# A decoder layer: the quantisation of activations moved from VectorE to GpSimd and ScalarE

**Profiler page.** How to read it: one execution, slowest core, us unless ns; L and a number is a source line. 1 busy time by engine, 2 the same in 40 slices (tenths; PEclk the granted TensorE clock), 3 DMA queues, 4 the chain that set the end, 5 groups by cost and what they waited for, 6 DMA issues and landing times.

```text
span 230.0 us, 4318 instructions; the slowest of 8 cores (227.6 to 230.0 us)
## 1 busy us (share of the span) xinstructions
PE 188.9 (82%) x1700; PEld 156.7 (68%) x1700; DVE 150.1 (65%) x311; ACT 110.1 (48%) x225; POOL 87.4 (38%) x98
## 2 busy tenths in 40 slices
PE   0779949999999999999354923497898999999993
PEld 0767638987778777766244702366898999899971
DVE  0784794999779444536579997877366565656053
ACT  2165988146346667776380343012656367435020
POOL 2492004469320811102298181002949554245000
PEclk9999995699999999999955785558999999999998
DMA  6859940000099200006996000004000006300002
GB/s 157 234 115 231 294 92 1 3 6 1 6 282 279 97 3 3 3 3 208 323 314 194 1 0 0 0 3 152 37 3 0 0 3 233 146 3 0 0 0 91
DMA packets 5159, 20.24 MB, mean 88 GB/s; under 512 B 1324, under 2 KB 1900, under 8 KB 3380
## 3 DMA queue, kind: packets, MB, share of 16 engines
q1 hardware_dynamic: 4996, 19.92, 29.1%
q10 hardware_dynamic: 144, 0.07, 0.1%
HBM read 18.05 MB, written 0.52 MB: 81 GB/s over the span
## 4 chain that ended last, share of the span: by engine, by line
PE 60%; DVE 21%; ACT 6%; DMA 6%; issue 4%; POOL 2%; SPq 0%; DVEq 0%; POOLq 0%; ACTq 0%
PE banks L669 9%; PE banks L670 9%; PE banks L671 9%; PE banks L759 8%; PE banks L724 6%; PE banks L744 5%; DMA wqkv_raw<-wqkv 4%; PE banks L721 3%; ACT qst L526 3%; PE banks L742 2%; DMA qst<-qst 2%; DVE xn L977 1%; PE banks L933 1%; DVE xn L1131 1%; DVE tmp_w L1131 1%
## 5 line engine op out<-in xcount | busy, mean ns | idle before, releaser
L487 POOL TENSOR_TENSOR low<-raw,high 128x512 fp32r<-128x512 f32 x22 | 30.1, 1391 | 47.6 <-ACT high L608 47.5
L542 ACT ACTIVATE probs<-banks 128x512 f32<-128x512 f32 x40 | 22.9, 596 | 20.1 <-PE banks L744 17.1
L1015 DVE TENSOR_REDUCE negm<-banks 128x1 f32<-128x384 f32 (+3 forms) x44 | 25.4, 634 | 3.5 <-PE banks L724 3.3
L669 PE MATMUL banks<-xT_h,high 128*128 128x256 f32 x88 | 25.1, 285 | 0.0
L670 PE MATMUL banks<-xT_l,high 128*128 128x256 f32 x88 | 24.8, 282 | 0.0
L671 PE MATMUL banks<-xT_h,low 128*128 128x256 f32 x88 | 24.7, 281 | 0.0
L853 PE MATMUL banks<-ident_bf 128*128 128x128 bf16 x197 | 17.6, 265 | 6.6 <-ACT mask_r L499 6.6
L853 PEld LDWEIGHTS banks<-ident_bf 128*128 128x128 bf16 x197 | 16.6, 124 | 7.6 <-DMA cst<-consts 6.6
L724 PE MATMUL banks<-kst,qst 97*128 97x128 f32 (+3 forms) x64 | 20.2, 401 | 0.0
L608 ACT ACTIVATE high<-raw 128x512 fp32r<-128x512 f32 (+1 forms) x33 | 19.0, 641 | 0.1
L721 PE MATMUL banks<-mask_r 128*128 128x128 f32 (+2 forms) x44 | 14.1, 321 | 3.7 <-DMA qst<-qst 3.7
(11 more groups left out here) (211 smaller groups left out, 480.9 us busy)
## 6 DMA issues: line engine op xcount, KB each, us to landing
raw<-ffn SPq DMA_DIRECT2D x11, 1060.0 KB, 10.8
wqkv_raw<-wqkv SPq DMA_DIRECT2D x2, 576.0 KB, 9.8
x<-x SPq DMA_DIRECT2D x2, 512.0 KB, 6.6
wo_raw<-wo SPq DMA_DIRECT2D x1, 1024.0 KB, 10.3
w_raw<-w SPq DMA_DIRECT2D x1, 1024.0 KB, 7.2
qst<-qst SPq DMA_DIRECT2D x3, 256.0 KB, 8.7
ga_raw<-ga SPq DMA_DIRECT2D x1, 512.0 KB
d_raw<-d SPq DMA_DIRECT2D x1, 512.0 KB, 8.8
```

Source lines behind the costliest of these rows:

```text
L487: pool.tensor_tensor(low[i][:, a:b], raw[i][:, a:b], high[i][:, a:b].bitcast(F32), ALU.subtract).then_inc(lo_ready, 1)
L542: act.activation(probs[:, (n - 1) % PROBS, :, :], bank("scores", qt, u).rearrange("p (h q) -> p h q", q=P), ACT.Exp, scale=SCALE).then_inc ...
L669: pe.matmul(to, w_hi, m_hi, start=start, stop=False, skip_group_check=True)
L1015: dve.tensor_reduce(negm[:, qt, h0:h0 + heads], bank("max", qt, u)[:, 0:heads * n].rearrange("p (h n) -> p h n", n=n), AX.X, ALU.max, nega ...
```

**Old kernel.**

| | before |
|---|---|
| median of 3 runs | 232.48 us (232.19 to 248.75) |
| profiled execution | 231.8 us, span of its slowest core 230.0 us |
| busy over the span | TensorE 82%, VectorE 65%, ScalarE 48%, GpSimd 38% |
| 112 to 158 us | the two quantised products |
| granted TensorE clock, 118 to 127 us | 0.50 of full speed |

**Computes.**

```
def _smooth_quant_linear(x, w):
    amax_x = jnp.max(jnp.abs(x), axis=0)
    amax_w = jnp.max(jnp.abs(w), axis=0)
    s = jnp.sqrt(jnp.maximum(amax_x, EPS) / jnp.maximum(amax_w, EPS))
    s = jnp.maximum(s, EPS)
    xs = x / s
    ws = w * s
    x_scale = jnp.maximum(jnp.max(jnp.abs(xs), axis=-1, keepdims=True), EPS) / QMAX
    w_scale = jnp.maximum(jnp.max(jnp.abs(ws), axis=-1, keepdims=True), EPS) / QMAX
    x_q = jnp.clip(jnp.round(xs / x_scale), -QMAX, QMAX)
    w_q = jnp.clip(jnp.round(ws / w_scale), -QMAX, QMAX)
    return x_q @ w_q.T * x_scale * w_scale.T

h = _smooth_quant_linear(xe, guw)
gate, up = jnp.split(h, 2, axis=-1)
a = jax.nn.silu(gate) * up
return _smooth_quant_linear(a, dw)
```

**Change tried.**

`rowmax` becomes two steps: one for the activations (i = 0), one for the weights (i = 1), and `q_rows` likewise. ScalarE copies the activations' inverse row scales from PSUM to `q_row`. The new step `quantise_x` then has GpSimd multiply one tile by `q_row`, and ScalarE apply the column scale and add the rounding constant, then subtract it. `quantise` on VectorE keeps only the weights. `gated_a` works on two token tiles in one instruction. `dqT` has a place of its own in memory. The list of steps is rearranged: between `s_cols.0` and the first product only `split.1` is left ahead of the quantisation, `split.2` comes after `quantise_x.0.3`, `split.3` after `s_cols.1`, and the `fill` steps are placed and numbered anew. The core of the diff:

```diff
+            def quantise_x(n, k):
+
+                src, tmp, _ = x_side(n)
+                tokens = product_of(n)[3]
+                pool.wait_ge(*((xnT_ready, TT), (aT_ready, TT // 2))[n])
+                pool.wait_ge(row_copied, n + 1)
+                pool.tensor_tensor(tmp[:, k, 0:tokens], src[:, k, :], q_row[:, 0:tokens], ALU.mult).then_inc(x_rows, 1)
...
+            def q_rows(n, i):
+                if i:
+                    return
+                tokens = product_of(n)[3]
+                act.wait_ge(q_rows_ps, 3 * n + 1)
+                if n:
+                    act.wait_ge(x_rows, KT)
+                act.activation(q_row[:, 0:tokens], bank("q_rows", n, i)[:, 0:tokens], ACT.Copy).then_inc(row_copied, 1)
+
+            def quantise_x(n, k):
+
+                _, tmp, dst = x_side(n)
+                tokens, m = product_of(n)[3], KT * n + k + 1
+                act.wait_ge(consts_ready, 8)
+                act.wait_ge(x_rows, m)
+                act.activation(tmp[:, k, 0:tokens], tmp[:, k, 0:tokens], ACT.Identity, bias=magic[:, 0:1], scale=sc[:, n, 3, k:k + 1])\
+                   .then_inc(x_cols, 1)
+                act.wait_ge(x_cols, m)
+                act.activation(dst[:, k, 0:tokens], tmp[:, k, 0:tokens], ACT.Identity, bias=magic[:, 1:2]).then_inc(x_int, 1)
...
             def quantise(n):
-                turns = [(0, 0), (0, 1), (1, 0), (1, 1)] + [(i, k) for k in range(2, nk) for i in range(2)]
...
-                    dve.scalar_tensor_tensor(tmp[:, k, 0:cols], src[:, k, :], sc[:, n, 3 - i, k:k + 1], ps[i][:, 0:cols], ALU.mult, ALU.mult)\
-                       .then_inc(done[0], 1)
+                    dve.scalar_tensor_tensor(tmp[:, k, :], src[:, k, :], sc[:, n, 2, k:k + 1], ps, ALU.mult, ALU.mult).then_inc(done[0], 1)
...
-                    dve.tensor_scalar(dst[:, k, 0:cols], tmp[:, k, 0:cols], MAGIC, MAGIC, ALU.add, ALU.subtract).then_inc(done, 1)
+                    dve.tensor_scalar(dst[:, k, :], tmp[:, k, :], MAGIC, MAGIC, ALU.add, ALU.subtract).then_inc(w_int, 1)
...
             def gated_a(t0):
-                for tt in (t0, t0 + 1):
-                    dve.wait_ge(th_ready, tt + 1)
-                    dve.scalar_tensor_tensor(th[:, tt, :], th[:, tt, :], 1.0, hid[:, tt, 0:INNER], ALU.add, ALU.mult).then_inc(gate_ready, 1)
...
+                tiles = slice(t0, t0 + 2)
+                dve.wait_ge(th_ready, t0 + 2)
+                dve.scalar_tensor_tensor(th[:, tiles, :], th[:, tiles, :], 1.0, hid[:, tiles, 0:INNER], ALU.add, ALU.mult).then_inc(gate_ready, 1)
...
-s_cols.0 load.4 turned2.3 load.5 split.1 s_rows.0 fill.9 q_rows.0 fill.15 fill.6 fill.14 split.2 w_rows.0
-product rowmax.0 quantise.0 split.3 xp turn_a.0 undo.0 undo.1 undo.2 turn_a.2 undo.3 gated_a.0 gated_a.2
+split_context.3.1 ln2_stats.3 fill.12 load.4 fill.10 ln2_norm.3 fill.23 xmax.3 fill.4 amax.0 turn2.3 s_cols.0
+split.1 fill.28 rowmax.0.0 s_rows.0 load.5 fill.3 fill.4 turned2.3 turned_d.0 fill.18 fill.10 q_rows.0.0
+fill.14 turned_d.2 quantise_x.0.0 rowmax.0.1 quantise_x.0.1 xp quantise_x.0.2 quantise.0 fill.6 fill.8
+q_rows.0.1 w_rows.0 product quantise_x.0.3 split.2 undo.0 undo.1 turn_a.0 undo.2 fill.10 undo.3 gated_a.0
```

More of the change, by code:

```diff
@@ L78 @@
 scores.1.7 values.1.5 scores.2.0 values.1.6 ln2_norm.0 sums.1.1 values.1.7 scores.2.1 max.3.9 scores.2.2
[L79 to L87, removed]
@@ L88 @@
-scores.3.13 values.3.11 scores.3.14 values.3.12 scores.3.15 values.3.13 load.1 values.3.14 turned2.2
-values.3.15 split_context.3.0 turn_d.0 sums.3.1 context.3.1 turn_d.2 split_context.3.1 out.3 dmax_of.0 load.2
-dmax_of.2 wmax fill.4 fill.5 fill.19 ln2_stats.3 ln2_norm.3 xmax.3 load.3 turned_d.0 turn2.3 turned_d.2 amax.0
-s_cols.0 load.4 turned2.3 load.5 split.1 s_rows.0 fill.9 q_rows.0 fill.15 fill.6 fill.14 split.2 w_rows.0
-product rowmax.0 quantise.0 split.3 xp turn_a.0 undo.0 undo.1 undo.2 turn_a.2 undo.3 gated_a.0 gated_a.2
@@ L93 @@
[L93 to L97, removed]
@@ L98 @@
-down.7 split.10 main.9 main.10 hidden.8 low.9 hidden.9 down.8 low.10 hidden.10 yd down.9 down.10 rank.0 rank.1
-store.1
+max.3.10 max.3.12 scores.2.3 max.3.8 max.3.11 turn2.0 xmax.0 split_small values.2.0 scores.2.4 context.1.1
+max.3.13 turned2.0 max.3.14 values.2.1 values.2.2 scores.2.5 scores.2.6 max.3.15 scores.2.7 values.2.3
+split_context.1.1 values.2.4 rows.3 ln2_stats.1 values.2.5 scores.2.8 out.1 scores.2.9 scores.2.10 sums.2.0
+values.2.6 values.2.7 values.2.8 values.2.9 values.2.10 ln2_norm.1 context.2.0 scores.2.11 scores.3.0 turn2.1
@@ new lines @@
+xmax.1 scores.3.1 scores.3.2 scores.3.3 split_context.2.0 sums.2.1 context.2.1 turned2.1 turn_w.0 values.2.11
+values.3.0 split_context.2.1 values.3.1 values.3.2 scores.3.4 scores.3.5 scores.3.6 turned_w.0 out.2 wmax_of.0
+scores.3.7 scores.3.8 ln2_stats.2 turn_w.1 values.3.3 values.3.4 values.3.5 wmax_of.1 turn_w.2 wmax_of.2
+turned_w.1 turn_w.3 scores.3.9 turned_w.2 values.3.6 turned_w.3 wmax_of.3 values.3.7 values.3.8 scores.3.10
+scores.3.11 turn2.2 scores.3.12 ln2_norm.2 scores.3.13 scores.3.14 xmax.2 scores.3.15 values.3.9 values.3.10
@@ new lines @@
+values.3.11 load.1 load.2 values.3.12 values.3.13 values.3.14 sums.3.0 values.3.15 context.3.0 turn_d.0
+split_context.3.0 turned2.2 turn_d.2 sums.3.1 context.3.1 out.3 dmax_of.0 dmax_of.2 wmax load.3
+split_context.3.1 ln2_stats.3 fill.12 load.4 fill.10 ln2_norm.3 fill.23 xmax.3 fill.4 amax.0 turn2.3 s_cols.0
+split.1 fill.28 rowmax.0.0 s_rows.0 load.5 fill.3 fill.4 turned2.3 turned_d.0 fill.18 fill.10 q_rows.0.0
+fill.14 turned_d.2 quantise_x.0.0 rowmax.0.1 quantise_x.0.1 xp quantise_x.0.2 quantise.0 fill.6 fill.8
@@ new lines @@
+q_rows.0.1 w_rows.0 product quantise_x.0.3 split.2 undo.0 undo.1 turn_a.0 undo.2 fill.10 undo.3 gated_a.0
+turn_a.2 fill.4 gated_a.2 fill.6 turned_a.0 turned_a.2 amax.1 s_cols.1 split.3 rowmax.1.0 s_rows.1 fill.6
+q_rows.1.0 quantise_x.1.0 quantise_x.1.1 q_rows.1.1 w_rows.1 product2 fill.25 rowmax.1.1 fill.14 quantise.1
+undo2 fill.5 ln3_stats.0 ln3_stats.1 fill.7 ln3_norm.0 ln3_norm.1 turn3.0 fill.10 turn3.1 fill.15 split.4
+low_in router main.0 logits main.1 load.6 main.2 split.5 split.6 route w_turn y main.3 low.0 hidden.0 low.1
@@ L100 @@
+hidden.1 low.2 low.3 main.4 main.5 low.4 hidden.2 split.7 hidden.3 down.0 hidden.4 down.1 split.8 load.9
+down.2 load.10 low.5 main.6 hidden.5 store.0 low.6 hidden.6 down.3 down.4 main.7 down.5 low.7 split.9 main.8
+down.6 low.8 hidden.7 down.7 split.10 main.9 main.10 hidden.8 low.9 hidden.9 down.8 low.10 hidden.10 yd down.9
+down.10 rank.0 rank.1 store.1
 """.split()]
@@ L107 @@
 RINGS = ((PROJECTING, (0, 1, 2, 3, 4, 5)), (ATTENDING, (0, 1, 2, 3, 4)), (SIDE, (5,)), (LATER, (0, 1, 2, 3)), (("product",), (4, 5, 6, 7)))
-BANKS_OF = {"s_rows": 2, "q_rows": 2, "product": TT, "product2": JT}
+BANKS_OF = {"s_rows": 2, "product": TT, "product2": JT}
 def banks_of_steps():
@@ L184, in program @@
         ones, half = sb("ones", [P, HD]), sb("half", [P, 2, KT])
-        ln_eps = sb("ln_eps", [P, 1])
+        ln_eps, magic = sb("ln_eps", [P, 1]), sb("magic", [P, 2])
         bq_sb, bkv_sb, bo_bc = sb("bq_sb", [P, KT]), sb("bkv_sb", [2 * HD, 1]), sb("bo_bc", [P, D])
@@ L213, in program @@
         d_raw, dT = second.take("d_raw", [P, TT, INNER]), second.take("dT", [P, IT, T])
+        q_row = second.take("q_row", [P, T])
         inner = Region(shared, 4 * 8192)
@@ L217, in program @@
         aT, tmp_a = inner.take("aT", [P, IT, TO]), inner.take("tmp_a", [P, IT, TO])
-        tmp_d = inner.take("tmp_d", [P, IT, T])
+        tmp_d, dqT = inner.take("tmp_d", [P, IT, T]), inner.take("dqT", [P, IT, T], BF16)
         third = Region(shared, 44 * 1024)
@@ L251, in program @@
         wrow, xp = ints.take("wrow", [P, 2, D]), ints.take("xp", [P, JT, D])
-        aqT, dqT = sb("aqT", [P, IT, TO], BF16, at=second.at), sb("dqT", [P, IT, T], BF16, at=second.at + 1024)
+        aqT = sb("aqT", [P, IT, TO], BF16, at=second.at)
         banks = ctx.enter_context(nc.psum_tensor("banks", [P, 8, T], F32))
@@ L293, in program @@
         qp_ps, qp_ready, x_int, w_int, scaled = sig("qp_ps"), sig("qp_ready"), sig("x_int"), sig("w_int"), sig("scaled")
+        row_copied, x_rows, x_cols = sig("row_copied"), sig("x_rows"), sig("x_cols")
         h_ps, hid_ready, th_ready, gate_ready, a_ready, abs_ready = (sig("h_ps"), sig("hid_ready"), sig("th_ready"), sig("gate_ready"),
@@ L317, in norm_count, with x_side @@
             return TT * i + tt + 1
+        def x_side(n):
+            return ((xnT, aT)[n], (tmp_x, tmp_a)[n], (xqT, aqT)[n])
         def product_of(n):
@@ L428, in _ @@
             for n, (dst, value) in enumerate(((ones[:, :], 1.0), (half[:, 0, :], 0.5), (half[:, 1, :], -0.5), (ln_eps[:, :], LN_EPS),
+                                              (magic[:, 0:1], MAGIC), (magic[:, 1:2], -MAGIC),
                                               (kst[KROWS:P, :].bitcast(F32), 1.0), (kst[KROWS:MROW, :].bitcast(F32), 0.0))):
@@ L491, in _ @@
```

(66 more changed lines are left out.)

**Forecast.** VectorE was taken to bound the kernel where the change acts. 232.5 - 3.8 (first product) - 0.6 (second product, gates) + 0.8 (displaced splits) = 228.9 us; predicted 228.8 us, range 226.3 to 231.8 us.

**Outcome.** Change in run time: -0.55%.

| | before | after |
|---|---|---|
| median of 20 runs | 232.63 us | 231.17 us |
| ratio | | 0.9945, 95% interval 0.9927 to 0.9964 |
| busy: VectorE, ScalarE, GpSimd | 150.1, 110.1, 87.4 us | 146.9, 118.4, 93.9 us |
| span of the slowest core in the profile | 230.0 us (core 7) | 230.3 us (core 6) |

The gain is about 1.3 us (0.55% of 232.63), where 3.7 us were forecast. The ratio leaves out executions in which the cores of one die ran at a lower clock (before: up to 249.07 us), which is why it says 0.55% and the two medians of all runs 0.63%. 231.17 us lies in the range, near its upper end. The two profiled cores can be laid side by side: the first column maximum (`amax`) starts at 113.75 us before and at 113.60 us after, and the last rounding of the second product ends at 152.11 and 152.26 us. Between these points nothing was gained.

A forecast was written before the change was run, and what follows sets the result against it.

The forecast's parts named there:

- relief of VectorE: First quantised product: activations' scalings and roundings leave VectorE, both sides rounded about 130.7 us against 134.48, 3.8 us saved.
- TensorE's work behind it simply starts earlier: Behind the first product's quantisation: TensorE's work just moves forward with the saving; no separate time was priced.
- paired gates save 0.3 us: Gates behind the first product: working on two token tiles per instruction saves 0.3 us.
- displaced splits lose 0.8 us: GpSimd's weight splits move back, one into the second product, and hold up small VectorE operations there: 0.8 us lost.
- the narrower second product saves 0.3: Second product: only two tiles a side and activations half as wide, so the same relief saves just 0.3 us.
- The forecast's own way to the other side: Every weight rounding waits for a GpSimd operation (4 x 1.3 us), splits stall the second product: 233.5 us; no separate chance.

**Why the prediction was right about the first roundings and wrong about the gain.**

**The main cause.** The change gained 0.55%, and that is attention's new order of steps, which the diff carries along. With the new quantisation but attention's old order the kernel was slower than before, 232.94 against 232.21 us (ratio 1.005, 1.0029 to 1.007). With attention's new order alone and the old quantisation it was faster, 231.22 against 231.99 us (0.996, 0.9934 to 0.9987). In both traces with the new order attention took 65.8 to 65.9 us, in both with the old one 67.2 to 67.3 us. Behind attention nothing was gained: from the first column maximum (amax) of the quantised block to VectorE's last operation the eight cores took 114.0 us before and after the change. The intervals of the whole change (0.9927 to 0.9964) and of attention's order alone overlap, so beside it the new quantisation shows no gain. The forecast never priced that part of the list. Which of the moved steps does it was not tried.

**Right: relief of VectorE.** The forecast had both operands of the first product rounded near 130.7 us instead of 134.48 us, because VectorE has eight operations less there. They were ready at 130.12 and 130.36 us. From the first row maximum to the last weight rounding the eight cores took 12.8 instead of 16.7 us.

That the times fit so closely is in part luck. The weights took 5.2 us on VectorE, not 4.2, as the first rounding took 1.52 us beside GpSimd; but they began at 124.96 us, not 125.9, because the small operation ahead took 0.74 instead of 1.14 us and the transposes 0.62 instead of 1.11 us, with TensorE's granted clock at 1.00 where it had been 0.50. On the other side GpSimd ended at 127.52 us, about 1.1 us sooner than forecast, and ScalarE took 1.5 us a tile where the forecast had 1.2 us and counted only the last one. The 0.5 us won ahead of the row maxima have nothing to do with VectorE's load: the transposes of the column scales took 1.06 instead of 1.94 us, at a clock of 1.00 instead of 0.77 from 113.5 to 118 us, and with attention's new order alone this stretch stayed at 4.21 us. So part of the 4.4 us is the newly placed idle matmuls' doing; how much was not tried.

**Wrong: "TensorE's work behind it simply starts earlier".** In the kernel before, 35 idle matmuls filled the time between the transposes and the first product; the new list has none there. TensorE idled 2.88 us until the first weight tile was rounded, its granted clock fell from 1.00 to 0.57 over the next 4 us (the two levels are 2.4 and 1.2 GHz), and the product took 5.08 us (4.5 to 6.4 us on the eight cores). From the last weight rounding to the last undo (the step that scales the product back) went 5.24 us instead of 3.29, so 2.0 of the 4.4 us were given back. With 40 idle matmuls put in that gap the clock stayed at 1.00, the product took 3.87 us and the stretch 3.82 us: 1.4 of the 2.0 us were the gap's, the cause of the other 0.5 us stays open. The Trainium skill, "TensorE: Matmul & The Clock Gate", section "What's actually happening", has the half clock as the array's default state, which activity releases. The traces agree: 0.57 behind the idle gap, 1.00 with the gap filled and nothing else changed.

**Wrong: paired gates save 0.3 us.** The forecast had four double-width gate operations cost less than eight single ones. They took 3.16 instead of 2.67 us. Both inputs of these operations lie in SBUF, and they are long while GpSimd works; the first product now ends while GpSimd is at one of its weight splits. With that split elsewhere they took 2.65 us; brought forward further by the 40 idle matmuls, 4.42 us. So the pairing itself is worth nothing here (2.65 against 2.67 us).

**Wrong in size: displaced splits lose 0.8 us, the narrower second product saves 0.3.** The forecast had GpSimd's moved weight split hold up small operations of the second product. Three of them (a column scale and two row scales, on two to four columns) grew from 0.17 to 1.23, 0.75 and 0.70 us: 2.2 us lost. With the split taken out of the second product the first two fell to 0.17 us, and the third stayed at 0.68 us, as it waits for the change's own GpSimd multiplication. The forecast had the mechanism, priced it for less than one stall of the longest kind, and for the second product did not see that the new work itself stalls. The narrower second product saved 0.1 us, not 0.3: from the last inverse row scale to the last rounding the cores took 3.4 instead of 3.6 us by the medians (3.43 and 3.55).

**The sum as it came out**, from the medians over the cores: 0.5 + 3.9 us won, and 0.1 us by the narrower second product; 2.0 us lost to the product, 0.6 at and behind the gates, 1.0 and 1.1 in the second product. That leaves 38.7 us against 38.5 from the first column maximum to the last rounding of the second product: no gain. Most of the saving can be had: with no split between the products and the clock kept up this stretch took 35.3 us. But then the kernel took 233.99 us against 232.09. The two moved splits kept GpSimd busy through the routing of the experts, and TensorE waited 4.3 us for that chain instead of 0.9. The forecast's own way to the other side had every weight rounding wait for GpSimd and the displaced splits stall the second product, and the saving eaten up. One of four weight roundings waited (1.52 us); the second half of it came true, with the fallen clock beside it, which that sentence did not have.

The Trainium skill, "SBUF — State Buffer", section "SBUF: two separate sides", has a port pair that VectorE and GpSimd share under an exclusive lock held for a whole instruction, taken by VectorE's two-port modes and by its operations with two SBUF inputs. The trace of the changed kernel agrees in where the waits end: the row-scale operation of the second product that starts at 147.91 us took 0.70 us and ended when the first of GpSimd's two multiplications (1.40 / 2 us from 147.87) did. Two scalings with one input in PSUM took 1.41 us together from 124.96 us, beside GpSimd's multiplications, and 0.73 us each when GpSimd had stopped. In which mode the small operations with one input run, no row shows.

**What to carry to other kernels.**

Work moved from VectorE to GpSimd is not off VectorE's path if VectorE still has operations that take both inputs from SBUF, or small operations on a few columns, at the same time: count what GpSimd runs beside every link of the chain, also where the displaced GpSimd work lands. When a change makes TensorE wait in a new place, or takes idle matmuls out of an old one, look at its granted clock behind that gap before carrying a saving further. And when a diff rearranges the order of steps, price the part outside its subject too; here that part was the whole gain.

**What the runs showed of the hardware that was not expected.**

- A VectorE operation on 128x2 elements took 1.23 us beside a running GpSimd operation, and 0.17 us with that GpSimd work moved away. The reciprocal right behind it took 0.17 us with GpSimd still at work. A reduction over 128x128 elements in the routing chain took 0.29 us beside GpSimd, too: not all operations wait.
- ScalarE's two passes took 0.80 us (scale and bias from memory) and 0.72 us (bias from memory, bf16 out) for 128x512, where its copies take 0.58 to 0.60 us. I had priced both at 0.58 us, so ScalarE, at 1.5 us a tile, and not GpSimd, at 1.24 us, paced the activations.
- One weight split is about 5.4 us of GpSimd's work. The changed kernel took 231.2 us; with the split of the second product put later 229.8 us, and with the split of the first product put there too 234.8 us.
